# A kernel of two transformer layers whose SyncE reports the end of two stages before it has issued their stores

## The chip, the cores and the metric

The kernel runs on one core of a Trainium2 chip. The time is the device time of one execution in microseconds (us), as the median of several runs. The core has five engines that work side by side, each with an instruction stream of its own: TensorE (PE, matmuls; PEld is its loading of the stationary operand), VectorE (DVE), ScalarE (ACT), GpSimd (POOL) and SyncE (SP). SP computes nothing here: it issues all of the kernel's DMAs and waits on semaphores.

## The reference

Two layers work on x of 2 x 1024 tokens of 256 numbers, in float32. Each layer adds an attention and a feed-forward part to x, both from the layer-normed x.

- Layer 0, attention: 16 heads of 16 dimensions, causal, computed twice from the same queries, keys and values: once with plain scores, and once with scores to which Gaussian "splat" features of the queries and keys are added (8 per head, each a Gaussian term and the same term times a tanh). The two outputs are blended.
- Layer 0, feed-forward: SwiGLU of width 768 with weights rounded to 8-bit floats.
- Layer 1, first part: a Hopfield memory with 256 entries and 8 heads of 128, three rounds of scores, entmax-1.5 and a mean of the values.
- Layer 1, second part: causal attention with queries, keys and values from latents (16 heads of 16 dimensions, half of them turned by rope), and then a mixture of 7 routed experts and a shared one, 2 of the 7 for each token.

```python
x = x + L0_attn(layernorm(x)) + L0_ffn(layernorm(x))
x = x + L1_attn(layernorm(x)) + L1_ffn(layernorm(x))
```

## The kernel before

The program is a list of eleven stages: constants, first norm, queries and keys (`QueriesAndKeys`), SwiGLU with the start of the attention (`Together`), attention, output and memory, Hopfield, latent projections (`LatentProjections`), attention again, output and experts, store. Every stage has one method for each engine, which writes that engine's instructions in an order set by hand. `two_layer_kernel` runs through the list once for each engine.

Stages are divided by a barrier of one semaphore, `stage_end`: behind its part of stage n each engine adds 1 to it and waits until it has reached 5 (n + 1). The four computing engines add their 1 behind a drain. SP adds its 1 when it has issued the last DMA of its part; it does not wait for that DMA to land.

In `QueriesAndKeys` TensorE computes, for eight rounds (four blocks of 512 tokens, queries and keys in turn), the projections and the features; ScalarE and VectorE turn them into the tiles `hi`, `lo` (a number split in two) and `fs` (the features). SP stores each round into the DRAM tensors `rec_q` and `rec_k`: four stores of `hi` and `lo` behind `lo_made` (line 348), four of `fs` behind `f_steps` (line 352), 256 KB each. The tiles are double-buffered, and VectorE waits on the landing of earlier stores before it writes them again. After its last round VectorE has no more work in the stage.

The next stage, `Together(AttentionStart, SwiGLU)`, is a stream of matmuls on TensorE (line 133 is the helper that issues a group of them), with ScalarE's silu and VectorE's products behind it. After it has added the first four tiles of output to x, POOL runs `AttentionStart.clear`: it waits for the landing of all stores of queries and keys (`wait_stored`, lines 355 to 359) and then fills the places of the attention's operands with ones and zeros (lines 756 and 758). SP waits for the same stores and then for POOL's fills (line 764), and loads the operands of the first two groups of heads from `rec_q` and `rec_k` (line 739).

`LatentProjections` does for layer 1 what `QueriesAndKeys` does for layer 0. Four blocks of 512 tokens have four parts each (line 1757 stores two tiles of each part, of 256 KB each). After the stores of the third block, SP waits until the first two blocks are landed and until POOL has filled the places, and loads the operands of group 0 (16 loads, line 739); the stores of the fourth block stand behind those loads on SP's queue.

In `Attention` TensorE's first instruction waits for the operands of group 0 (`loaded`) and then computes the maxima of the scores (lines 921 to 929), which VectorE reduces (line 1003). Ahead of its own list POOL fills the places of the groups to come (lines 1039 and 1041). SP's first issue there is the row of maxima of group 0 (line 890), and the loads of the following groups stand behind it. The stores of the latents are waited for by VectorE at its first result (`turn`) and by SP ahead of the loads of group 4.

Of the kernel before, what the change touches and what calls it, by code (L numbers as in the profile page):

```python
# [39 lines left out]
def f32(x):  # L40
    return x.bitcast(F32)


class Kernel:


    def __init__(self, nc, ctx, ins, out):
        self.nc, self.ctx, self.ins, self.out = nc, ctx, ins, out
        self.scopes = [ctx]
        self.stages = []  # L50
        self.n = 0
        self.taken, self.free = [], []
        self.stage_end = self.sem("stage_end")
# [43 lines left out]

class Stage:


    def pe(self, e):
        pass
# [199 lines left out]
class QueriesAndKeys(Stage):  # L302
# [4 lines left out]


    ROUNDS = 2 * NB

    def __init__(self, k, rounding):
        self.k, self.rounding = k, rounding
# [26 lines left out]
    def sp(self, e):  # L339
        k = self.k  # L340
        for n in range(self.ROUNDS):
            i, s = n // 2, n % 2
# [18 lines left out]
    def pe(self, e):  # L361
        def dims(n):
            i, s = n // 2, n % 2
            x = slice(i * 512, i * 512 + 512)
            for c in range(DC):
                w = slice(s * D + c * P, s * D + (c + 1) * P)
                if n >= 2:
                    e.wait_ge(self.raw_made, 2 * (2 * (n - 2) + c + 1))
                products(e, self.dims[s][c][:], three(
                    lambda a: self.wh[:, a, w], lambda a: self.wl[:, a, w],  # L370
                    lambda a: self.xh[:, a, x], lambda a: self.xl[:, a, x])).then_inc(self.dims_in, 1)
# [3 lines left out]
        dims(0)  # L375
        for n in range(self.ROUNDS):
            s = n % 2
            if n + 1 < self.ROUNDS:
                dims(n + 1)
# [9 lines left out]
    def act(self, e):  # L389
# [4 lines left out]
        def squares(n):  # L394
            s = n % 2
            for c in range(DC):
                m = 2 * n + c
                e.wait_ge(self.dims_in, m + 1)
                if n >= 2:
                    e.wait_ge(self.gauss_in, n - 1)  # L400
                    e.wait_ge(self.dir_in, n - 1)
                    e.wait_ge(self.lo_made, m - 3)
                e.activation(self.raw[s][c][:], self.dims[s][c][:], ACT.Copy).then_inc(self.raw_made, 1)
                e.activation(self.sq[s][c][:], self.dims[s][c][:], ACT.Square).then_inc(self.raw_made, 1)
# [8 lines left out]
        squares(0)  # L413
        for n in range(self.ROUNDS):
            s = n % 2
            if n + 1 < self.ROUNDS:
                squares(n + 1)
# [22 lines left out]
    def dve(self, e):  # L440
# [6 lines left out]
        def split(n):  # L447
            i, s, scale = n // 2, n % 2, (HD ** -0.5, 1.0)[n % 2]
            for c in range(DC):
                m = 2 * n + c  # L450
                e.wait_ge(self.raw_made, 2 * m + 1)
                if i:
                    e.wait_ge(self.sent[2 * s + c], 32 * i)
                e.tensor_scalar(self.hi[s][c][:], self.raw[s][c][:], scale, None, ALU.mult).then_inc(self.hi_made, 1)
                e.wait_ge(self.hi_made, m + 1)
                e.scalar_tensor_tensor(self.lo[s][c][:], self.raw[s][c][:], scale, f32(self.hi[s][c][:]),
                                       ALU.mult, ALU.subtract).then_inc(self.lo_made, 1)
# [19 lines left out]
        split(0)  # L477
        for n in range(self.ROUNDS):
            i, s = n // 2, n % 2
# [1226 lines left out]
class LatentProjections(Stage):  # L1706
# [4 lines left out]


    PARTS = ((0, 0), (1, 0), (0, 1), (1, 1))

    def __init__(self, k, operands, place):
        self.k, self.operands = k, operands
# [4 lines left out]
        with k.scope():  # L1721
# [17 lines left out]
            "cleared down dh_made dl_made a_in b_in ta_made tb_made summed th_made tl_made v_in v_out")  # L1739
        self.sent = [k.sem("sent") for _ in self.PARTS]  # L1740

# [3 lines left out]
    def sp(self, e):  # L1745
# [6 lines left out]
        for i in range(NB):  # L1752
            for n, (s, c) in enumerate(self.PARTS):
                scratch, h0 = (k.rec_q, k.rec_k)[s], (i // 2) * H + c * 8
# [14 lines left out]
    def pe(self, e):  # L1769
# [27 lines left out]
        def part(i, n):  # L1797
            s, c = self.PARTS[n]
            m, c0 = 4 * i + n, c * P
            if m >= 2:  # L1800
                e.wait_ge(self.ta_made, m - 1)
            products(e, self.pa[m % 2][:],
                     xs(i, "ka", c0) + lat(i, "kd", c0) if s else lat(i, "qa", c0)).then_inc(self.a_in, 1)
            if m >= 2:
                e.wait_ge(self.tb_made, m - 1)
            products(e, self.pb[m % 2][:], xs(i, "kb", c0) if s else lat(i, "qb", c0)).then_inc(self.b_in, 1)
# [35 lines left out]
    def act(self, e):  # L1842
# [29 lines left out]
        def part(i, n):  # L1872
            e.wait_ge(self.summed, 4 * i + n + 1)
            if i:
                e.wait_ge(self.sent[n], 32 * i)
            e.activation(self.th[n], self.ta[n % 2][:], ACT.Copy,
                         scale=1.0 if self.PARTS[n][0] else HD ** -0.5).then_inc(self.th_made, 1)

# [35 lines left out]
    def dve(self, e):  # L1914
# [23 lines left out]
        def rest(i, n):  # L1938
            m = 4 * i + n
            e.wait_ge(self.th_made, m + 1)  # L1940
            e.scalar_tensor_tensor(self.tl[n], self.ta[m % 2][:], 1.0 if self.PARTS[n][0] else HD ** -0.5,
                                   f32(self.th[n]), ALU.mult, ALU.subtract).then_inc(self.tl_made, 1)
# [414 lines left out]
def two_layer_kernel(nc, ins, out):  # L2357
    with ExitStack() as ctx:
        k = Kernel(nc, ctx, ins, out)
        todo = stages(k)  # L2360
        block = ctx.enter_context(nc.Block())

        def tensor(e):
            for n, stage in enumerate(todo):
                stage.pe(e)
                e.drain().then_inc(k.stage_end, 1)
                e.wait_ge(k.stage_end, 5 * (n + 1))

        def scalar(e):
            for n, stage in enumerate(todo):  # L2370
                stage.act(e)
                e.drain().then_inc(k.stage_end, 1)
                e.wait_ge(k.stage_end, 5 * (n + 1))

        def vector(e):
            for n, stage in enumerate(todo):
                stage.dve(e)
                e.drain().then_inc(k.stage_end, 1)
                e.wait_ge(k.stage_end, 5 * (n + 1))

        def gpsimd(e):
            for n, stage in enumerate(todo):
                stage.pool(e)
                e.drain().then_inc(k.stage_end, 1)
                e.wait_ge(k.stage_end, 5 * (n + 1))

        def sync(e):
            for n, stage in enumerate(todo):
                stage.sp(e)
                e.sem_inc(k.stage_end, 1)  # L2390
                e.wait_ge(k.stage_end, 5 * (n + 1))
        block.tensor(tensor)
        block.scalar(scalar)
        block.vector(vector)
        block.gpsimd(gpsimd)
        block.sync(sync)


# [94 lines left out]
```

## Time and profile before

| | |
|---|---|
| time, median of 3 runs | 2231.86 us (2227.19 to 2234.72) |
| profiled execution, its own time | 2233.73 us |
| its span | 2232.0 us |
| TensorE busy | 1925.8 us, 86% of the span |
| VectorE busy | 1577.6 us, 71% |
| ScalarE busy | 1290.4 us, 58% |
| GpSimd busy | 569.5 us, 26% |
| DMA | 88.80 MB, 40 GB/s in the mean |

The span runs from the first to the last instruction; the execution's own time has a little around it. Busy times overlap, as the engines work side by side, so they do not add up to the span. The chain that ended last is read back from the last instruction, at each step to what released it. In timelines, SPq stands for an issue by SP's queue, and the text in brackets behind an instruction is the idle time of its engine before it and what ended that. A line with a q behind the engine's name (DVEq L2378) is the report of an engine at the end of a stage.

### The profile page before, as it was taken

Reading aid. Unit: us, or ns where it says so; the run is one execution under the profiler, and the core shown is the slowest. Engines: PE = TensorE matmul, PEld = TensorE weight load, DVE = VectorE, ACT = ScalarE, POOL = GpSimd, SP = SyncE. Lnnn points to the kernel's source line nnn. Section 1 sums busy time; section 2 is a strip of 40 time slices with the busy share of each in tenths; the row PEclk is TensorE's granted clock in tenths of the full one; section 3 lists DMA queues with packets and bytes.
Section 4 is the critical chain, followed back from the end, with each engine's and each line's share of the span. In section 5 each row is a group of like instructions: output and inputs, shape, how many; then the busy total and the mean of one; then the engine's idle time right before and its main releaser. Section 6 shows DMA issues by size and latency. Waiting matters only on the chain.

```text
span 2232.0 us, 31836 instructions
## 1 busy us (share of the span) xinstructions
PE 1925.8 (86%) x10258; PEld 1381.6 (62%) x10258; DVE 1577.6 (71%) x3593; ACT 1290.4 (58%) x2904; POOL 569.5 (26%) x1065
## 2 busy tenths in 40 slices
PE   4969999999999878777788987877767799997998
PEld 3557566656655457666667776665655466655787
DVE  7745777777777258999996889998366576744544
ACT  3532466667666434888876688887432366674211
POOL 1003111211211213444443334443144011112400
PEclk9989899999999899777889988887987699998899
DMA  2533223313320100000000000000025222101000
GB/s 104 188 114 72 56 53 72 72 42 68 72 58 16 64 1 0 1 1 1 1 1 1 1 1 1 1 1 1 1 79 140 57 58 53 35 2 63 1 1 38
DMA packets 39028, 88.80 MB, mean 40 GB/s; under 512 B 10960, under 2 KB 13136, under 8 KB 37840
## 3 DMA queue, kind: packets, MB, share of 16 engines
q1 hardware_dynamic: 38864, 86.78, 15.1%
q8 instruction: 83, 1.36, 0.3%
q14 instruction: 81, 0.66, 0.1%
HBM read 59.09 MB, written 27.26 MB: 39 GB/s over the span
## 4 chain that ended last, share of the span: by engine, by line
PE 59%; DVE 25%; ACT 9%; issue 4%; SPq 1%; POOL 1%; DMA 1%; POOLq 0%; ACTq 0%; DVEq 0%
PE pss L945 11%; PE px L925 10%; PE po L959 9%; DVE st L1643 6%; DVE st L1639 4%; PE pz L1354 4%; ACT sw L1425 4%; DVE top L1653 3%; PE pg L133 3%; PE pu L133 3%; PE py L2101 3%; PE pss L1342 2%; PE px L921 2%; ACT sw L1410 2%; PE py L133 2%
## 5 line engine op out<-in xcount | busy, mean ns | idle before, releaser
L1003 DVE TENSOR_REDUCE negmax<-px 128x2 f32<-128x1024 f32 (+1 forms) x480 | 518.1, 1115 | 179.9 <-PE px L925 147.7
L983 ACT ACTIVATE probs<-pss 128x512 f32<-128x512 f32 (+3 forms) x1152 | 491.9, 496 | 235.0 <-PE pss L945 221.1
L945 PE MATMUL pss<-queries,keys 97*128 97x512 f32 (+3 forms) x1152 | 352.0, 384 | 4.1 <-ACT probs L983 3.6
L925 PE MATMUL px<-keys,queries 96*128 96x512 f32 (+3 forms) x1152 | 343.8, 398 | 3.2 <-DVE negmax L1003 2.7
L1496 POOL TENSOR_SCALAR rp<-sw,tau 128x256 f32<-128x256 f32 x576 | 271.9, 499 | 79.5 <-DVE st L1643 72.4
L1327 PE MATMUL pt<-ident,sw 128*128 128x128 f32 x768 | 172.9, 373 | 129.9 <-ACT sw L1425 71.2
L1049 POOL TENSOR_SCALAR_AFFINE_SELECT probs<-probs 128x512 f32<-128x512 f32 x192 | 121.8, 635 | 608.8 <-ACT probs L983 608.8
L945 PEld LDWEIGHTS pss<-queries,keys 97*128 97x128 f32 x1152 | 196.0, 192 | 104.4 <-ACT probs L983 52.3
L1398 ACT ACTIVATE ra<-sw,neg 128x256 f32<-128x256 f32 x576 | 243.2, 516 | 1.9 <-DVE neg L1608 1.9
L925 PEld LDWEIGHTS px<-keys,queries 96*128 96x128 f32 x1152 | 210.6, 204 | 49.8 <-DVE negmax L1003 32.7
L1342 PE MATMUL pss<-again,sw 128*128 128x256 f32 x1024 | 238.7, 396 | 0.3 <-ACT sw L1418 0.2
L1327 PEld LDWEIGHTS pt<-ident,sw 128*128 128x128 f32 x768 | 117.7, 188 | 185.3 <-ACT sw L1425 177.6
L959 PE MATMUL po<-probs,vals 128*32 128x512 f32 (+3 forms) x2304 | 220.6, 501 | 6.4 <-ACT weighed L990 5.7
L1342 PEld LDWEIGHTS pss<-again,sw 128*128 128x128 f32 x1024 | 204.4, 202 | 31.1 <-ACT sw L1418 1.8
L1643 DVE BATCH_NORM_STATS2 st<-rp 128x6 f32<-128x512 f32 x288 | 196.4, 684 | 1.2 <-POOL rp L1496 1.2
L1639 DVE BATCH_NORM_STATS2 st<-ra 128x6 f32<-128x512 f32 x288 | 188.5, 676 | 7.4 <-ACT ra L1398 7.1
L1425 ACT ACTIVATE sw<-sw,neg 128x256 f32<-128x256 f32 x384 | 168.4, 501 | 32.0 <-DVE neg L1608 32.0
L1410 ACT ACTIVATE sw<-pt 128x512 f32<-128x512 f32 x192 | 111.9, 588 | 73.8 <-PE pt L1327 73.8
L1653 DVE MAX8 top<-sw 128x8 f32<-128x256 f32 x384 | 130.5, 403 | 9.9 <-ACT sw L1418 9.9
L1354 PE MATMUL pz<-to_out,sw 128*128 128x256 f32 x512 | 121.1, 398 | 8.6 <-issue 4.7
L959 PEld LDWEIGHTS po<-probs,vals 128*32 128x32 f32 x2304 | 61.1, 110 | 107.0 <-issue 50.2
L1342 PE MATMUL pss<-vals,xt 128*128 128x256 f32 x512 | 116.3, 387 | 9.7 <-ACT sw L1418 9.5
(361 smaller groups left out, 2696.0 us busy)
## 6 DMA issues: line engine op xcount, KB each, us to landing
queries<-rec_q SPq DMA_DIRECT2D x128, 128.0 KB, 3.3
keys<-rec_k SPq DMA_DIRECT2D x96, 128.0 KB, 3.1
queries<-rec_q SPq DMA_DIRECT2D x128, 64.0 KB, 3.2
keys<-rec_k SPq DMA_DIRECT2D x96, 64.0 KB, 3.0
rec_q<-fs SPq DMA_DIRECT2D x16, 256.0 KB, 4.3
rec_k<-fs SPq DMA_DIRECT2D x16, 256.0 KB, 4.5
rec_q<-vals SPq DMA_DIRECT2D x16, 256.0 KB
rec_k<-vals SPq DMA_DIRECT2D x16, 256.0 KB
```

Source lines behind the costliest of these rows:

```text
L925: x = e.matmul(to[:, n, :], ops.qs[p][0:KROW, w + n, t * P:(t + 1) * P], keys[0:KROW, c:c + width], start=not shared, stop=n == bank[-1] i ...
L945: e.matmul(tl.pss[scores % 3][:, 512 - width:512], keys[0:KROW + 1, j * P:(j + 1) * P], ops.qs[p][0:KROW + 1, w, q1 - width:q1], start=Tru ...
L959: x = e.matmul(tl.po[32 * n:32 * n + 32, 512 - width:512], self.vals[:, u // H * QT + j, u % H, :], tl.probs[unit % self.ring][:, n, 512 - ...
L983: e.activation(tl.probs[unit % self.ring][:, w, 512 - width:512], tl.pss[scores % 3][:, 512 - width:512], ACT.Exp).then_inc(self.exp_made, 1)
L1003: e.tensor_reduce(tl.negmax[g % 2][:, c // 512, w:w + number, t], self.parts_of(px, width, number), X_AXIS, ALU.max, negate=True).then_inc ...
L1327: x = e.transpose(self.pt[n % 2][:, 2 * h + c, :], self.view(g, q)[:, h, c * P:(c + 1) * P], k.ident[:])
L1342: x = e.matmul(self.pss[n % 2][:, h, :], lhsT, rhs[:, 4 * half + h, c, :], start=c == 0, stop=c == 1)
L1398: x = e.activation(self.ra[n % 7][:, :, h], self.view(g, q)[:, h, :], ACT.Relu, bias=self.neg[c][:, 2 * q + h:2 * q + h + 1])
L1425: x = e.activation(self.view(g, q)[:, h, :], self.view(g, q)[:, h, :], ACT.Relu, bias=self.neg[c][:, 2 * q + h:2 * q + h + 1])
L1496: x = e.tensor_scalar(self.rp[rp % 6][:, :, h], self.view(g, q)[:, h, :], -BIG, self.tau[c][:, 2 * q + h:2 * q + h + 1], ALU.min, ALU.max)
L1639: e.bn_stats(st[:, q, :], self.ra[self.bn_a % 7][:].rearrange("p n h -> p (n h)")).then_inc(self.ra_read, 1)
L1643: e.bn_stats(st[:, q, :], self.rp[self.bn_p % 6][:].rearrange("p n h -> p (n h)")).then_inc(self.rp_read, 1)
```

## The change

SP's report of the end of a stage moves ahead of SP's part of that stage for two stages, `QueriesAndKeys` and `LatentProjections`, which get a flag. For the other nine stages it stays behind. SP's issues, its waits inside a stage and its wait for the whole barrier behind the stage stay as they are, as do all other engines' instructions.

```diff
 class Stage:
...
+    stores_go_on = False
...
 class QueriesAndKeys(Stage):
...
     ROUNDS = 2 * NB
+    stores_go_on = True
...
 class LatentProjections(Stage):
...
     PARTS = ((0, 0), (1, 0), (0, 1), (1, 1))
+    stores_go_on = True
...
         def sync(e):
             for n, stage in enumerate(todo):
+                if stage.stores_go_on:
+                    e.sem_inc(k.stage_end, 1)
                 stage.sp(e)
-                e.sem_inc(k.stage_end, 1)
+                if not stage.stores_go_on:
+                    e.sem_inc(k.stage_end, 1)
                 e.wait_ge(k.stage_end, 5 * (n + 1))
```

## Rows read from the trace of the kernel before

**Rows 1.** The cores: span and mean granted clock of TensorE.
```profile
core 0: 2232.0 us, clock 0.903
```
**Rows 2.** The page, part 4: the chain that ended last, shares by engine.
```profile
PE 59%; DVE 25%; ACT 9%; issue 4%; SPq 1%; POOL 1%; DMA 1%; POOLq 0%; ACTq 0%; DVEq 0%
```
**Rows 3.** Timeline of SP: start, duration (us), engine, line, operation, count.
```profile
132.69 4.53 SPq L352 DMA_DIRECT2D rec_k<-fs  x4
```
**Rows 4.** Timeline of VectorE, its last instruction of the first queries and keys.
```profile
126.42 0.68 DVE L501 TENSOR_TENSOR fs<-f,fs 128x512 fp32r<-128x512 f32 x1
```
**Rows 5.** Chain in order of time, 0 to 260: start, duration, what.
```profile
98.25 2.79 PE dims L133 x12
...
136.57 0.65 SPq L352
137.32 2.07 PE pg L133 x4
139.39 1.71 PE pu L133 x4
...
144.54 0.91 PE pu L133 x4
```
**Rows 6.** Waits, 136 to 143: us in total, times, longest.
```profile
PE pg L133 <- SPq L2390: 18.0, 1, 18.0
```
**Rows 7.** Stretches: busy time of each engine, PEclk, DMA share, GB/s.
```profile
100.00:104.00 4.00, 4.00 (x13) 2.14 (x12) 2.56 (x5) 1.85 (x4) 0.00 (x0) 1.00 0.85 287
...
120.00:124.00 4.00, 0.00 (x0) 0.00 (x0) 3.86 (x9) 0.11 (x1) 0.00 (x0) 0.74 0.64 189
...
140.00:144.00 4.00, 4.00 (x14) 3.16 (x13) 1.03 (x2) 2.65 (x4) 0.00 (x0) 0.70 0.01 3
...
204.00:208.00 4.00, 4.00 (x23) 4.00 (x23) 0.54 (x2) 0.00 (x0) 0.73 (x1) 0.59 0.00 0
```
**Rows 8.** Waits of SP's queue, 130 to 245.
```profile
SPq L764 <- POOL queries L758: 32.1, 1, 32.1
SPq L357 <- DMA rec_k<-fs: 4.1, 1, 4.1
```
**Rows 9.** Timeline of POOL, 100 to 260.
```profile
170.06 1.86 POOL L756 MEMSET keys<- 128x1024 f32 x2
...
211.11 0.72 POOL L663 TENSOR_TENSOR x<-x,y 128x256 f32<-128x256 f32 x1 [0.63 <-DVE y L655]
```
**Rows 10.** Timeline of TensorE, 190 to 245.
```profile
203.20 0.39 PE L133 MATMUL py<-dw,fh 128*128 128x256 f32 x1 [2.43 <-DVE fl L642]
...
211.95 0.39 PE L921 MATMUL px<-mask_q,identb 128*128 128x512 bf16 x1 [1.38 <-POOLq L2384]
```
**Rows 11.** Timeline of SP, last stores of the latent projections.
```profile
1712.62 2.61 SPq L1757 DMA_DIRECT2D rec_k<-vals x2
```
**Rows 12.** Timeline of VectorE, its last instruction of the latent projections.
```profile
1709.87 0.69 DVE L1941 SCALAR_TENSOR_TENSOR vals<-ta,vals 128x512 fp32r<-128x512 f32 x1 [1.81 <-ACT vals L1876]
```
**Rows 13.** Timeline of TensorE, its first instruction of the second attention.
```profile
1715.34 0.61 PE L921 MATMUL px<-mask_q,identb 128*128 128x512 bf16 x1 [8.26 <-SPq L2390]
```
**Rows 14.** The tile keys, 1707.9 to 1708.9: the last loads of group 0.
```profile
L739 SPq DMA_DIRECT2D keys<-rec_k x2: 419/420/420, 1707.9 to 1708.4; - x2
...
DMA to landing us min/median/max: 6.1/6.2/6.2
```
**Rows 15.** Stretches of 0.25 us behind those loads (columns of rows 7).
```profile
1712.00:1712.25 0.25, 0.00 (x0) 0.00 (x0) 0.00 (x0) 0.00 (x0) 0.00 (x0) 0.50 1.55 180
1712.25:1712.50 0.25, 0.00 (x0) 0.00 (x0) 0.00 (x0) 0.00 (x0) 0.00 (x0) 0.50 0.32 33
```
**Rows 16.** Chain in order of time, 1600 to 1800: the next group's operands.
```profile
1752.98 3.34 DMA keys<-rec_k
1756.37 0.61 PE px L921
```
**Rows 17.** Stretch in which the clock rises in the second attention.
```profile
1768.00:1772.00 4.00, 4.00 (x24) 1.94 (x16) 1.99 (x3) 1.42 (x4) 0.09 (x1) 0.68 0.00 0
```

## The prediction

> **What bounds the kernel now.** I read the list of cores first: one core, a span of 2232.0 us, a mean granted clock of 0.903 [rows 1]. Then the shares of the chain that ended last: TensorE holds 59% of it, VectorE 25%, ScalarE 9%, and SP's queue only 1% [rows 2]. So SP can matter at few places only. The change touches SP at the end of two stages, so I went there: SP's timeline for its last issue, the other engines' timelines for their last instruction, the waits at the boundary, and the chain across it.
>
> *End of the first queries and keys.* SP issues the last four stores of features from 132.69 on [rows 3]; the last issue starts at 136.57 and takes 0.65 us, so SP is through at 137.22, and TensorE's first matmul of the next stage starts at 137.32 [rows 5]. VectorE, the last of the other engines, ends at 126.42 + 0.68 = 127.10 [rows 4]. TensorE's own wait is 18.0 us and is put down to line 2390, the stage end in SP's stage list [rows 6]; it had run out of work at 119.3. The reader is to see that between 127.1 and 137.2 no engine computes: all wait until SP has issued stores whose landing nobody in this barrier needs.
>
> *End of the second queries and keys.* SP ends its last issue at 1712.62 + 2.61 = 1715.23 [rows 11], VectorE at 1709.87 + 0.69 = 1710.56 [rows 12], and TensorE starts the next stage at 1715.34 after an idle time of 8.26 us put down to line 2390 again [rows 13].
>
> **The change part by part.**
>
> *The report moved.* At both stages SP's increment comes before its stores instead of after. The stores, their order on SP and their waits stay, and the count of increments stays. No instruction is added, and SP's queue has nothing new in front of it. SP itself comes to the following stage no later than before, as it always had to issue the stores first.
>
> *Term 1, the first boundary.* The barrier now falls when VectorE is done. What a barrier takes from the last engine to TensorE, I read at the end of the next stage: POOL ends at 211.11 + 0.72 = 211.83 [rows 9], TensorE starts at 211.95 [rows 10], so 0.12 us. TensorE's first matmul would start at 127.10 + 0.12 = 127.22 instead of 137.32: 10.10 us earlier.
>
> Does the gain last through that stage? Its chain is TensorE's, four matmuls in 0.91 us once the clock is up [rows 5]. Three things could eat it.
>
> First, the stores now run beside the start of SwiGLU. SP's wait for the last of them took 4.1 us after 137.22 [rows 8], so they are landed at about 141.3. In the stage of queries and keys both ran at once already: twelve matmuls of the same 512 columns took 2.79 us from 98.25 on, or 0.2325 us each [rows 5], with the DMA share at 0.85 over 100 to 104 [rows 7]; SwiGLU without DMA has 0.91 / 4 = 0.2275 us. That is 2% over the 14 us of overlap, at most 0.3 us. I take nothing.
>
> Second, the next user of the stores. POOL clears the operands' places only when the stores are landed. Its memsets start at 170.06 [rows 9], and SP waited 32.1 us for them [rows 8] after its 4.1 us for the stores. Moved up by 10.1 they start at 159.96, still 18.7 us behind 141.3. So the cover holds, the operand loads of this stage move up with it, and nothing later in the kernel hangs on a fixed time. Price if that cover were gone: the whole 10.1 us.
>
> Third, the clock. TensorE runs at the lower level, 1.2 GHz, when it starts again: four matmuls take 1.71 us at 139.39 [rows 5], 0.4275 us each. A us at the low level therefore loses 1 - 0.2275 / 0.4275 = 0.47 us. The clock was granted at 0.74 over 120 to 124, so it had fallen by about 122, and at 0.70 over 140 to 144, so it was up (2.4 GHz) 1.6 us before 144, at 142.4 [rows 7]: 5.1 us after the restart. With the change TensorE pauses 8 us instead of 18, but starts at 127.2, after the fall. I take the same 5.1 us, and so no gain or loss. The ends: the restart at 203.20 [rows 10] has 0.59 over 204 to 208, up at about 207.3, 4.1 us after it [rows 7]; the restart at 1756.37 [rows 16] came up at 1770.6 only (0.68 over 1768 to 1772 [rows 17]), 14.2 us after it. From those, term 1 lies between 10.1 + 0.47 x 1.0 = 10.6 and 10.1 - 0.47 x 9.1 = 5.8. I stay at 10.1, as the row that it is nearest to is its own stage in this execution.
>
> The Trainium skill ("TensorE: Matmul & The Clock Gate", Part 1) says that the counter behind the clock gate runs freely and that a kernel's number of slow matmuls therefore differs from run to run; the trace agrees so far as its restarts took 4.1, 5.1 and 14.2 us to come up. By that rule term 1 is a draw between the ends above and not the same 5.1 us.
>
> *Term 2, the second boundary.* VectorE is done at 1710.56, so the barrier could fall at 1710.68, 4.66 us before 1715.34. But the next stage's first instruction on TensorE waits for the operands of group 0, which SP loads in the middle of the stage before. The last two of these loads were issued from 1707.9 and 1708.4 and landed 6.1 to 6.2 us after that [rows 14], at 1708.37 + 6.2 = 1714.57. This wait exists before too, hidden by the barrier. It ends last now. At the next group, the landing counted so fits TensorE's start to 0.05 us: 1752.98 + 3.34 = 1756.32 against 1756.37 [rows 16]. So TensorE starts at 1714.62, and the term is 0.72 us. Upper end 4.66 us, if the landing didn't hold it. Below nothing it can't go: the loads stand ahead of the remaining stores on SP's queue as before. POOL's memsets of the next stage start some 4.6 us earlier, beside nothing that TensorE needs.
>
> The DMA share falls from 1.55 to 0.32 at 1712.25 [rows 15], 2.3 us ahead of that landing. [...] By the bytes alone the term would be 3.0 us, by the landing it is 0.72; I keep the landing.
>
> *Sum.* 10.10 + 0.72 = 10.8 us. The profiled execution took 2233.73 us (its span of 2232.0 and 1.7 around it), so by its own time 2222.9 us; it lies 1.9 us above the median shown, 2231.86, from which it would be 2221.1. I say 2222, between the two.
>
> **The rivals.**
>
> *A. The landing doesn't hold the second boundary.* Then term 2 is 3.0 to 4.66 us and the time 2218 to 2220. For it: the bytes stop at 1712.25. Against: rows 16, where TensorE started right at a landing counted this way.
>
> *B. The clock comes up late in SwiGLU.* Term 1 shrinks to 5.8 us, the time is 2222 + 4.3 = 2226.3. For it: the 14.2 us after 1756.37. Against: there TensorE was interrupted by waits, SwiGLU feeds it back to back.
>
> *C. The gain is taken back behind the barrier.* Another wait is late instead, such as POOL's clear waiting for stores that land later when they share memory with SwiGLU. Time 2232. Against: the 18.7 us between the stores' landing and the first memset, all of which would have to go. Here belongs also that the change doesn't do what it says, because another engine still holds the barrier; VectorE's timeline has nothing between 127.10 and the next stage, so I see no candidate.
>
> *D. Slower: the clock stays low through SwiGLU.* One mechanism: with the short pause and the stores beside it the clock doesn't rise at the start of SwiGLU. A us at the low level costs 0.47 us, so the gain of 10.8 is used up at 10.8 / 0.47 = 23 us of low clock more than before, a rise at 127.2 + 5.1 + 23 = 155 instead of at 132; with low clock until 165 the time would be 2222 + 0.47 x 33 = 2237.5. For it: this chip kept the low level past 1756 for 14 us with TensorE at work. Against: 5.1 us were enough in this very stage.
>
> **How the numbers follow.** Forecast (2219.5 to 2225) 0.73, A 0.09, B 0.08, C 0.06, D 0.04. About 0.3%, 6.7 us, is what a measurement of this kernel can tell from no change; the forecast's 10.8 us is 4 us beyond it, and with runs that spread from 2227.19 to 2234.72 about a tenth of the forecast would still be read as no change. Faster: 0.66 + 0.09 + 0.04 of B = 0.79. Within 0.3%: 0.07 + 0.04 + 0.05 of C = 0.16. Slower: D and the rest of C, 0.05. Range: lowest with both upper ends from the median, 2231.86 - 10.6 - 4.66 = 2216.6, so 2216; highest with term 1 at 5.8 and term 2 at nothing from the profiled time, 2233.73 - 5.8 = 2227.9, so 2228. This leaves out most of C and D.
>
> **What would show it.** In the profile after: the first matmul of SwiGLU at about 127.2, its wait named after VectorE, with SP's stores still running to 137; SP's issues and their landing at the same times as before; POOL's first memset at about 160; the first Attention's first matmul at about 201.9; a rise of the clock near 132. At the second boundary: TensorE's first matmul waits for the landing of the keys, some 10.8 us earlier than 1715.34, so near 1704.5, while POOL's memsets begin about 4 us ahead of it. I am wrong if SwiGLU's first matmul starts later than 128, if the shift at 201.9 is much smaller than at 127.2 (B, C), or if TensorE's start at the second boundary follows VectorE's end at once (A).

## The result, and the profile after

Measured on one chip, run beside each other, 20 runs each: 2236.0 us before, 2226.76 us after, a ratio of 0.9952 with a 95% interval from 0.9929 to 0.9975. By the ratio that is 10.7 us less (2236.0 x 0.0048), and the interval reaches from 5.6 to 15.9 us; the two medians themselves lie 9.2 us apart. The prediction's sum was 10.8 us, its time 2222 us in a range from 2216 to 2228. In these 20 runs the kernel before is 4 us slower than the three runs on which the prediction's time stood, so the difference was met better than the time.

*First boundary.* Timelines of the profile after (start us, duration us, engine, line, operation; in brackets the idle time before it and what ended it): VectorE's last instruction of the stage, TensorE's first of the next, and SP's stores. They answer to [rows 3 to 6].

```profile
128.78 0.69 DVE L506 TENSOR_TENSOR fs<-f,fs 128x512 fp32r<-128x512 f32 x1
129.56 0.80 PE L137 MATMUL pg<-xh,gw 128*128 128x512 f32 x1 [10.09 <-DVEq L2384]
130.77 0.65 SPq L353 DMA_DIRECT2D rec_k<-hi  x1
...
135.47 4.66 SPq L357 DMA_DIRECT2D rec_k<-fs  x4
```

VectorE ends at 129.47, TensorE starts 0.09 us behind it, and its wait is named after VectorE's report. SP issues its last eight stores beside the matmuls and is through at 140.13, 10.66 us behind VectorE. In the profile before, TensorE's start came 10.22 us behind VectorE's end.

SP's own waits in the profile after (us in total, times, longest), which answer to [rows 8]:

```profile
SPq L769 <- POOL queries L763: 21.8, 1, 21.8
SPq L362 <- DMA rec_k<-fs: 3.1, 1, 3.1
```

POOL's timeline there, its first fill of each stage, which answers to [rows 9]:

```profile
161.51 1.87 POOL L761 MEMSET keys<- 128x1024 f32 x2
...
203.30 1.84 POOL L1044 MEMSET queries<- 128x1024 f32 x2 [0.17 <-POOLq L2390]
```

The stores are landed at about 143.3, 18.2 us ahead of POOL's first fill, which comes 31.95 us behind SwiGLU's first matmul (32.74 before). The first attention starts at 203.25 instead of 211.95.

*Second boundary.* Timelines of VectorE, POOL and TensorE in the profile after, which answer to [rows 11 to 13]:

```profile
1710.89 0.69 DVE L1947 SCALAR_TENSOR_TENSOR vals<-ta,vals 128x512 fp32r<-128x512 f32 x1 [1.81 <-ACT vals L1882]
...
1711.69 3.63 POOL L1044 MEMSET queries<- 128x1024 f32 x4 [1.49 <-DVEq L2384]
...
1716.11 1.30 PE L930 MATMUL px<-keys,queries 96*128 96x128 f32 x4 [8.00 <-DMA keys<-rec_k]
```

The tile keys there, the eight loads of group 0 (issue in ns, min, median and max, first and last start; then DMA to landing), which answer to [rows 14]:

```profile
L744 SPq DMA_DIRECT2D keys<-rec_k x8: 420/420/422, 1703.4 to 1709.4; - x8
...
DMA to landing us min/median/max: 4.1/5.5/6.5
```

The barrier falls 0.11 us behind VectorE's end, as POOL's fills show, but TensorE waits 4.4 us more for the keys: 1709.4 + 6.5 = 1715.9, against its start at 1716.11. The distance from VectorE's end to TensorE's start was 4.78 us before and is 4.53 us after.

*Where the single profile misleads.* By the two spans (2232.0 and 2229.2) the change is worth only 2.8 us. The stretch of the first attention in the profile before (columns of [rows 7]):

```profile
211.95:761.80 549.85, 534.86 (x3584) 322.50 (x3584) 381.92 (x448) 342.60 (x801) 99.43 (x164) 0.97 0.24 52
```

The same stage in the profile after:

```profile
203.25:762.30 559.05, 545.23 (x3553) 328.80 (x3584) 382.45 (x448) 342.62 (x801) 99.74 (x164) 0.95 0.23 51
```

The first attention, which has the same instructions, took 9.2 us longer at a mean clock of 0.95 instead of 0.97, and so the 8.7 us won at 203.25 seem gone at 762.3. Whether the change does that was the question for the experiments.

### The profile page after: what moved, and what is told of

Read it like the earlier page. It is cut to its first block and busy times, and to the rows that moved or that the text cites. A ratio compares the mean times of both kernels' runs of the same rounds, so it can differ in the third digit from the quotient of the medians.

```text
span 2229.2 us, 31789 instructions
## 1 busy us (share of the span) xinstructions
PE 1932.1 (87%) x10212; PEld 1386.1 (62%) x10258; DVE 1578.9 (71%) x3593; ACT 1290.7 (58%) x2904; POOL 571.4 (26%) x1065
## 5 line engine op out<-in xcount | busy, mean ns | idle before, releaser
L930 PE MATMUL px<-keys,queries 96*128 96x512 f32 (+3 forms) x1152 | 346.4, 400 | 24.4 <-DMA keys<-rec_k 19.8
L1430 ACT ACTIVATE sw<-sw,neg 128x256 f32<-128x256 f32 x384 | 168.4, 501 | 32.1 <-DVE neg L1613 32.1
```

What stands on the lines that cost most here:

```text
L930: x = e.matmul(to[:, n, :], ops.qs[p][0:KROW, w + n, t * P:(t + 1) * P], keys[0:KROW, c:c + width], start=not shared, stop=n == bank[-1] i ...
L1430: x = e.activation(self.view(g, q)[:, h, :], self.view(g, q)[:, h, :], ACT.Relu, bias=self.neg[c][:, 2 * q + h:2 * q + h + 1])
```

## The experiments

My theory was the prediction's: SP's issuing holds the first boundary (10 us), a landing holds the second one (under 1 us). The rivals were A of the prediction (the second boundary is worth 3 to 4.7 us), C (the stores come back as a later wait), and a new one, E: the earlier start makes the first attention 9 us longer. Ratios are to the kernel before in the same set of runs.

**One half alone.** The edit is the flag, taken from the latent projections in the first kernel and from the queries and keys in the second.

```diff
 class LatentProjections(Stage):
     PARTS = ((0, 0), (1, 0), (0, 1), (1, 1))
-    stores_go_on = True
```

> Only the queries and keys report early, the latent projections report at their end as before. My theory (the first boundary carries the gain, 10.1 us, the second 0.7 us): 10 us faster than before, ratio 0.9955; in the profile SwiGLU's first matmul 0.1 us behind VectorE's last instruction while SP still issues for some 10 us, and at the second boundary TensorE idle for 8.3 us until SP's end, as before. Rival A (the second boundary is worth 3 to 4.7 us): only 6 to 8 us faster than before. Rival E (the earlier start of SwiGLU makes the first attention longer, 559.1 us in the one profile after the change against 549.8 before): the first attention again near 559 us, with the clock up no earlier than 35 us after its first matmul; by chance alone it lies anywhere between 545 and 562.

Measured: 2225.12 us, ratio 0.9950 (0.9933 to 0.9968), so 11.2 us. TensorE's timeline at the two boundaries:

```profile
129.50 0.79 PE L137 MATMUL pg<-xh,gw 128*128 128x512 f32 x1 [10.07 <-DVEq L2383]
...
1705.32 0.61 PE L926 MATMUL px<-mask_q,identb 128*128 128x512 bf16 x1 [8.30 <-SPq L2398]
```

VectorE had ended at 129.39, SP ended 10.93 us later. The first half alone carries the gain. The first attention took 551.0 us here, with the earlier start.

> Only the latent projections report early, the queries and keys report at their end as before. My theory: no change that can be measured, 0.7 us faster; in the profile POOL's fills of the second attention start 0.15 us behind VectorE's last instruction, TensorE's first matmul waits for the landing of the keys, some 5 us behind VectorE's end. Rival A: 3 to 4.7 us faster and TensorE starts with the barrier. SwiGLU's first matmul 10 us behind VectorE's end, as before.

Measured: 2232.8 us, ratio 0.9993 (0.9973 to 1.0013). Timelines of TensorE and POOL:

```profile
138.34 0.79 PE L137 MATMUL pg<-xh,gw 128*128 128x512 f32 x1 [20.30 <-SPq L2398]
...
1709.49 3.62 POOL L1043 MEMSET queries<- 128x1024 f32 x4 [1.49 <-DVEq L2383]
...
1713.29 0.58 PE L925 MATMUL px<-mask_q,identb 128*128 128x512 bf16 x1 [7.38 <-DMA keys<-rec_k]
```

VectorE ended at 1709.39; the barrier fell with it and TensorE waited 3.90 us more for the keys, 0.9 us less than before. Rival A falls by the trace: TensorE does not start with the barrier. The ratio alone could not have told 0.7 from 4.7 us.

**The kernel before, a second time.**

> The kernel before once more, for a second profile and for the granted clock of each of its runs. My theory: time 2236 with runs from 2227 to 2252 that follow the mean granted clock, by some 2 us for each 0.001; the first attention's length differs from 549.8 us by as much as its low clock at the start does. Rival E: the first attention stays at 549.8 within 1 us, as in the first profile.

Measured: 2236.93 us, ratio 1.0006 (0.9985 to 1.0026). Timelines of VectorE and TensorE at the first boundary of its profile:

```profile
131.19 0.68 DVE L501 TENSOR_TENSOR fs<-f,fs 128x512 fp32r<-128x512 f32 x1
...
142.10 0.80 PE L133 MATMUL pg<-xh,gw 128*128 128x512 f32 x1 [22.67 <-SPq L2390]
```

Two stretches of its first attention:

```profile
260.00:264.00 4.00, 4.00 (x12) 2.26 (x15) 2.83 (x3) 2.28 (x4) 0.00 (x0) 0.50 0.02 4
264.00:268.00 4.00, 4.00 (x27) 1.94 (x20) 0.24 (x2) 1.47 (x3) 0.00 (x0) 0.81 0.00 0
```

Here, without the change, the first attention (from 216.14 to 774.7) took 558.6 us: the clock came up at 265.5 (0.81 over 264 to 268 is 2.5 of 4 us at the full level), 49.4 us behind its start, as in the profile after. There the rise is in these stretches:

```profile
248.00:252.00 4.00, 4.00 (x14) 1.81 (x17) 2.45 (x2) 1.85 (x4) 0.00 (x0) 0.50 0.02 4
252.00:256.00 4.00, 4.00 (x25) 2.35 (x19) 0.95 (x1) 2.29 (x5) 0.00 (x0) 0.93 0.00 0
```

And with the first half alone in these:

```profile
232.00:236.00 4.00, 3.81 (x13) 2.67 (x13) 2.23 (x3) 2.40 (x4) 0.00 (x0) 0.60 0.76 196
236.00:240.00 4.00, 4.00 (x25) 2.89 (x23) 3.38 (x4) 3.78 (x10) 1.27 (x2) 1.00 0.98 186
```

They read as a rise at 252.6, 49.3 us behind the start, and one at 235.2, 32.1 us behind it. Of all ten profiles in which the start of the first attention is unchanged, seven have it in 549.7 to 551.4 us, two in 558.5 to 559.1 and one in 556.8, and both lengths occur with either order of SP's report: of the long ones, one of the four with the late report at the first boundary and two of the six with the early one. So the earlier start does not by itself make the stage long, and rival E falls as it was stated; ten profiles are too few to say that both lengths are equally frequent in either order. The runs' spread has the same source: in 78 runs of the kernel before from these sets, the time falls by 1.84 us for each 0.001 of mean granted clock, and by the same 1.84 us in the 20 runs after. At a clock of 0.903 the fits give 2234.3 and 2227.0 us, 7.3 us apart; since 10.1 us of idling at the lower level no longer count in the mean, the clock after is higher by 10.1 x (0.903 - 0.5) / 2227 = 0.0018, worth 3.4 us, and the difference without chance of the clock comes to an estimated 10.7 us.

**More stores at the first boundary.** Both orders of the report got 12 more stores of 256 KB behind the last round (the features once more, to a place that nothing reads).

```diff
+        for m in range(3):
+            for r in range(4):
+                e.dma_start(k.rec_x[m * H:(m + 1) * H, r * NS:(r + 1) * NS, :],
+                            f32(self.fs[1][r][:])).then_inc(self.x_sent, 16)
```

> The kernel before, with 12 more stores of 256 KB behind the last round of queries and keys (the last feature tiles once more, to a place that nothing reads; waited for with the other stores). The last four stores took SP 4.53 us, so 12 take 13.6 us. My theory (the barrier stands for SP's issuing, nothing else): SwiGLU's first matmul 23.7 us behind VectorE's last instruction instead of 10.1, and the kernel 13.6 us slower than before, ratio 1.006. Rival F (another thing holds the barrier, such as the landing of stores or the drains): a distance other than SP's end plus 0.1 us.

> The changed kernel with the same 12 more stores. My theory: SwiGLU's first matmul still 0.1 us behind VectorE's last instruction; SP is through some 24 us behind it and the stores are landed some 28 us behind it, still ahead of POOL's first fill (32 us behind it), so the time is that of the changed kernel, ratio 0.995 to before, 23 us faster than the kernel before with the same stores. Rival C (the stores come back as a later wait): POOL's fills start later than 33 us behind VectorE's end, or the matmuls of SwiGLU run slower while stores are under way: over 0.24 us each at the full clock.

Measured: with the late report 2244.05 us, ratio 1.0037 (1.0013 to 1.0060); with the early report 2223.87 us, ratio 0.9940 (0.9918 to 0.9962). Timelines of VectorE, SP and TensorE with the late report:

```profile
129.38 0.68 DVE L507 TENSOR_TENSOR fs<-f,fs 128x512 fp32r<-128x512 f32 x1
...
140.14 9.57 SPq L357 DMA_DIRECT2D rec_x<-fs  x12
...
149.82 0.79 PE L133 MATMUL pg<-xh,gw 128*128 128x512 f32 x1 [29.55 <-SPq L2397]
```

The same and POOL's first fill with the early report:

```profile
127.31 0.69 DVE L512 TENSOR_TENSOR fs<-f,fs 128x512 fp32r<-128x512 f32 x1
...
128.09 0.79 PE L137 MATMUL pg<-xh,gw 128*128 128x512 f32 x1 [8.39 <-DVEq L2391]
...
140.96 10.13 SPq L362 DMA_DIRECT2D rec_x<-fs  x12
...
160.88 1.87 POOL L767 MEMSET keys<- 128x1024 f32 x2
```

With the late report the 12 stores put TensorE's start 19.8 us behind VectorE's end and cost 8.3 us by the ratio. I had said 13.6 us: the 12 issues took 9.57 us, 0.80 us each, not the 1.13 us of the four before them. With the early report TensorE starts 0.09 us behind VectorE although SP issues until 151.09, and the time is that of the changed kernel. Between the two lie 0.0097, or 21.7 us, for a difference of 19.7 us at the boundary. POOL's first fill keeps its 32.8 us behind SwiGLU's start, and SwiGLU's matmuls run at full pace beside the stores: between 140 and 152 the DMA share was 0.87 to 0.98 and the clock full, and neighbouring matmuls of 512 columns started 0.23 us apart. Rivals F and C fall.

**Earlier loads at the second boundary.** If a landing holds TensorE there, loads that land earlier must move its start. The first form issues the 16 loads of group 0 behind the second part of the third block; the second spreads them over the pauses of SP's queue.

```diff
-            if i == 2:
-                for n in range(4):
-                    e.wait_ge(self.sent[n], 64)
...
-                ops.load(k, e, 0)
+                if (i, n) == (2, 1):
+                    for m in range(4):
+                        e.wait_ge(self.sent[m], 64)
...
+                    ops.load(k, e, 0)
```

> The changed kernel, with the loads of group 0 of the second attention issued behind the second part of the third block instead of behind its fourth, some 6 us earlier. My theory (the landing of the keys holds TensorE at the second boundary): they land at or before VectorE's end, TensorE's first matmul of the second attention starts within 1 us of VectorE's last instruction instead of 4.5 us behind it, and the kernel is 3 to 4 us faster than the changed kernel, less what the later stores cost ScalarE, up to 2 us. Rival A (not the landing): TensorE's start stays some 4.5 us behind VectorE's end.

Measured: 2219.73 us, ratio 0.9930 (0.9910 to 0.9951; five runs). Timelines of ScalarE, VectorE and TensorE:

```profile
1698.98 0.63 ACT L1882 ACTIVATE vals<-ta 128x512 fp32r<-128x512 f32 x1 [6.79 <-DMA rec_q<-vals]
...
1702.15 0.69 DVE L1947 SCALAR_TENSOR_TENSOR vals<-ta,vals 128x512 fp32r<-128x512 f32 x1 [1.82 <-ACT vals L1882]
...
1702.95 0.61 PE L926 MATMUL px<-mask_q,identb 128*128 128x512 bf16 x1 [7.46 <-DVEq L2384]
```

TensorE now starts 0.11 us behind VectorE: it was the landing. But ScalarE waited 6.79 us for stores that stood behind the loads, and VectorE ended 88.9 us behind the stage's first issue, against 85.0 in the profile after. From that first issue to TensorE's start it is 89.0 us, where the changed kernel has 89.5: the wait was moved, not removed, and the better time of these five runs (4.9 us by the ratios, whose intervals overlap) is not explained by this place. Their mean clock was 0.906 against 0.903, which at 1.84 us for each 0.001 is worth an estimated 5.5 us.

```diff
+                if i == 2:
...
+                    for _ in islice(loads, (4, 5, 3, 4)[n]):
+                        pass
```

> The changed kernel with the 16 loads of group 0 of the second attention spread behind the four parts of the third block, 4, 5, 3 and 4 of them, in the pauses of SP's queue, so that no store of that block is issued later than before by more than 0.5 us. With all 16 behind the second part TensorE did start 0.1 us behind VectorE, but VectorE's end came 3.9 us later, as ScalarE waited 6.8 us for the stores behind the loads. My theory: now the loads land before VectorE's end and VectorE's end moves by less than 1 us, so the stage of latents takes some 85.5 us from SP's first issue to TensorE's start in the second attention instead of 89.5, and the kernel is 3 to 4 us faster than the changed kernel. Rival: the loads and the stores share one bandwidth, the stores land later all the same, and ScalarE's wait takes 2 to 4 us of it back.

Measured: 2230.0 us, ratio 0.9969 (0.9951 to 0.9986). TensorE's timeline:

```profile
1703.61 1.31 PE L934 MATMUL px<-keys,queries 96*128 96x128 f32 x4 [3.63 <-DVEq L2391]
...
1744.51 1.31 PE L934 MATMUL px<-keys,queries 96*128 96x128 f32 x4 [12.12 <-DMA keys<-rec_k]
```

In the trace it does what was expected: TensorE starts 0.15 us behind VectorE, VectorE's end stays at 85.0 us, and the stage takes 85.1 us instead of 89.5. The time doesn't show it: the interval overlaps that of the changed kernel, from the wrong side. The mean clock of its 12 runs was 0.900, against 0.903 in the 20 of the changed kernel, and at 0.903 its fit gives 2224.2 us against 2227.0. So the runs alone leave it open; the next kernels, which contain it, speak for a gain.

**The clock at the start of an attention.** Two matmuls more, whose result is not read, behind each of the 20 groups of maxima ahead of the first group of heads, in both attentions.

```diff
+                if g == 0:
+                    for _ in range(2):
+                        e.matmul(tl.pss[2][:], k.identb[:], k.mask_q[:].rearrange("p w q -> p (w q)"),
+                                 start=True, stop=True)
```

> The changed kernel with two more matmuls of 512 columns behind each of the 20 groups of maxima ahead of the first group of heads, in both attentions; their result is not read. Six profiles so far show the first attention in 549.8 to 551.4 us or in 558.6 to 559.1, before the change and after it alike. My theory (chance of the clock: at the level of 1.2 GHz TensorE takes until 30 or until 50 us after its first matmul to get back to 2.4 GHz): with the clock kept up in the maxima the length is below 550 in this profile, by the 24 us of low clock at 0.47 us each at most 11 us below, and 11 us less in the other mode; the runs' spread is smaller and the kernel 5 to 15 us faster than the changed kernel. If the matmuls added don't keep the clock up: up to 8 us slower in each attention. Rival E (the earlier start makes the attention long): 559 us again.

Measured: 2220.98 us, ratio 0.9932 (0.9907 to 0.9958), 4.5 us better than the changed kernel by the ratios, whose intervals overlap. The profile's first attention took 555.1 us, not under 550: a miss. Stretches of it:

```profile
212.00:216.00 4.00, 3.93 (x21) 2.22 (x21) 3.71 (x5) 0.00 (x0) 0.00 (x0) 1.00 0.00 0
...
228.00:232.00 4.00, 1.49 (x7) 0.94 (x7) 2.19 (x2) 1.66 (x2) 0.00 (x0) 0.92 0.54 153
...
244.00:248.00 4.00, 4.00 (x16) 2.21 (x18) 2.80 (x3) 2.28 (x4) 0.00 (x0) 0.50 0.00 0
```

The maxima ran at the full clock and took 22.8 us from VectorE's first reduction to the row, 25.7 us in the profile before. But behind them TensorE waited for the row of maxima and for ScalarE (busy 1.49 of 4 us), the clock fell at 231.4, and it stayed low until 248.4. The low stretch was moved behind the maxima.

**A version that beats both.** In the profile before, and with the spread loads too, TensorE waits another 12 us in the second attention, for the operands of group 1, whose loads SP starts behind the row of maxima of group 0 [rows 16]. The next kernel takes the spread loads and puts these loads ahead of the row; the one after it adds the two matmuls of above.

```diff
         yield from self.maxima(0)
...
+        if self.ops.nk == 1:
+            yield "load", self.ops.early, None, None
         yield "rows", 0, None, None
```

> The kernel with the spread loads, and SP also issues the loads of group 1 of the second attention ahead of the row of maxima of group 0 instead of behind it. After the change TensorE still waits 12.1 us for the landing of these loads, which SP starts only 0.6 us behind that row. My theory (at this place too the end is set by a landing that SP's order makes late): the wait of 12.1 us goes, the scores then wait for the row's landing, some 2 us behind its issue; 10 us less than with the spread loads, so 14 us faster than the changed kernel, ratio to before 0.989. Rival: the time comes back at the first scores or in a clock that stays low, and the ratio is 0.995.

Measured: 2211.68 us, ratio 0.9877 (0.9843 to 0.9910), 27.5 us less than before and 16.8 us less than the changed kernel by the ratios. Timelines of TensorE and SP:

```profile
1712.26 0.61 PE L933 MATMUL px<-mask_q,identb 128*128 128x512 bf16 x1 [3.58 <-DVEq L2394]
...
1717.77 0.77 SPq L748 DMA_DIRECT2D queries<-rec_q  x2
...
1741.43 0.58 SPq L902 DMA_DIRECT2D queries<-rows  x1
```

The wait is gone: the loads are issued 24 us ahead of the row, and the second attention takes 289.1 us instead of 300.9 (300.9 is the shortest of the nine profiles in which that stage is unchanged or only its first loads are moved; the longest is 306.6). With the 4.4 us of the boundary that makes 16.2 us.

> The same with the two added matmuls behind each group of maxima ahead of the first group of heads. With them alone the changed kernel's profile took 22.8 us instead of 25.9 for the first attention's maxima, and its second attention 294.5 us against 301 to 307 elsewhere. My theory: 3 to 8 us less than without them, ratio to before 0.986; with the wait of 12.1 us gone TensorE also keeps its 2.4 GHz through the start of the second attention. Rival (the clock falls a little later instead): no difference from the kernel without them.

> The same kernel as the one before in this list, a second time, to see how far two sets of runs of one kernel lie apart: by chance alone within 6 us of each other.

These two are one kernel (the second one's name is a slip). Measured: 2205.44 us, ratio 0.9857 (0.9829 to 0.9884), and 2205.8 us, ratio 0.9869 (0.9840 to 0.9899), at mean clocks of 0.919 and 0.917 instead of 0.906. This is the fastest version here, some 30 us below the kernel before. The same stretch of the second attention, first without the added matmuls and then with them:

```profile
1736.00:1740.00 4.00, 2.92 (x9) 1.35 (x8) 3.58 (x4) 0.00 (x0) 0.00 (x0) 0.50 0.00 0
...
1736.00:1740.00 4.00, 4.00 (x26) 2.42 (x26) 3.46 (x4) 2.49 (x7) 1.27 (x2) 1.00 1.04 192
```

With them the clock is at the full level from 1712 on in both profiles, as was expected, where without them it is low until 1745.8; the second attention takes 285.7 and 283.5 us instead of 289.1. In the times, the intervals overlap with that of the kernel without the added matmuls, so their own share, some 2 to 4.5 us by the ratios where 3 to 8 were expected, is not settled.

## Why the prediction was right, and where it was not

*The report moved, term 1.* Right. The distance from VectorE's end to TensorE's start is 10.2, 10.2 and 11.4 us in the three profiles with the late report and unchanged stores, and 0.09 to 0.11 us in all with the early one. The half alone was worth 11.2 us. The three covers held as argued: matmuls beside stores kept their pace, the fills had 18 us of room, and the clock rose 3.5 us behind SwiGLU's restart (0.87 over 132 to 136 in the profile after) instead of the 5.1 us taken. By stretches of 1 us the rise comes 2.9 to 6.2 us behind this restart in the 13 profiles: 2.9 to 5.1 us in the four with the late report, 3.3 to 6.2 us in the nine with the early one. The Trainium skill ("TensorE: Matmul & The Clock Gate", Part 1) says that this moment varies from run to run of one kernel; the trace agrees, and the 5.1 us of one profile was one draw. One of the ends was misread: the clock was still at the full level at the restart at 203.20, fell at 203.8 (0.92 over 203 to 204) and was low for 3.4 us and not for 4.1, which puts the upper end of term 1 at 10.9 us instead of 10.6.

*Term 2.* Right in mechanism and, within what the profiles tell, in size: 0.72 us was said, 0.25 us (4.78 to 4.53) and 0.9 us (4.78 to 3.90) were read in two profiles, and earlier loads moved TensorE's start as the landing rule asks. In four profiles with the late report at this place the distance from VectorE's end to TensorE's start is 4.3 to 4.8 us, in four with the early report and unmoved loads 3.9 to 4.5 us. The 4.3 is from the late report with more stores, where TensorE already waits for the keys: the landing can end last in the old order too, and the term is then nothing. The other candidate, 3.0 us by the bytes alone, rested on a misreading. The 16 loads are 1536 KB, and in the trace of the kernel before the last of their 384 packets of 4 KB ends at 1714.01, 0.56 us ahead of the landing at 1714.57. What fell at 1712.25 was the DMA share, not the end of these bytes, so the 2.3 us are no time between last byte and landing, what spoke for rival A was not there, and by the bytes alone the term would have been 1.3 us.

*The sum's level.* Missed by 4.8 us: 2222 was said, 2226.76 measured. The term is the starting point, 2231.86 or 2233.73 us. The kernel before has a median of 2236.0 us in 20 runs, and again in 78; three runs and one profile were below it by chance. From 2236.0 us the same sum gives 2225.2 us. As it stands, the measured time lies outside the forecast's own band (2219.5 to 2225) and beside the 2226.3 us of rival B, which did not happen: by the time alone the wrong rival would have been picked, and that it lies within the range is owed to the bound that B's late clock set.

*The clock's place.* I looked for its chance in SwiGLU (rivals B and D), with up to 4.3 us. It lies in the first attention, where the clock comes up 30 or 50 us behind the start: some 9 us, before and after alike. This step was missing, and with it the range from one profile to the next.

*What would show it.* Two of my signs were given as times from the start of the span, and by their letter they failed: SwiGLU's first matmul came at 129.56, not at 127.2 (I had named 128 as the limit), and the second boundary lay at 1716.1, not near 1704.5. The first moved because VectorE itself ended later, at 129.47 instead of 127.10; with the old order it ended at 131.87 in the second profile. The second moved with the first attention's length. Given as a distance from VectorE's end, both signs hold.

*The rivals.* A fell with the second half alone, C and F with the added stores, E with the first half alone and the second profile of the kernel before. B and D occurred in none of the nine profiles with the early report, where the clock was up 6.2 us behind the restart at the latest.

## What to carry to other kernels

A barrier between stages should count only what the next stage needs: an engine that merely issues stores can report before it issues them, if whoever reuses their tiles waits on their landing. Look behind such a barrier for the wait that it hid; here one boundary gave its whole 10 us and the other under 1 us of 4.8, because a load in the same queue landed just as late. State what a profile is to show as a distance between two events of one place, and compare stages, not spans, where runs of one kernel differ by more than the change is worth.

## What the runs showed of the hardware that was not expected

- TensorE can be busy 4.00 of 4 us by the profile's count and still be granted the lower clock: so from 244 to 252 in the profile after and from 260 to 264 in the second profile of the kernel before (3.86 of 4 us over 256 to 260). The first attention has two lengths for that, 9 us apart.
- The mean granted clock goes with most of the spread between runs of one kernel: 1.84 us for each 0.001, with 2.2 us left over (standard deviation) in the 78 runs of the kernel before, which reach from 2222.37 to 2250.66 us.
- Stores of 256 KB in a row cost SP between 0.80 us (12 of them in 9.57 us) and 1.17 us each (four in 4.66 us), the 16 loads some 0.46 us each.
